# First attention of a fused transformer block, computed per query half and woven with the layer jobs

**Trace summary.** The page is one execution under the profiler, slowest core; times in us unless marked ns, Lnnn a source line. Parts: engine busy times, 40 slices in busy tenths (PEclk is TensorE's granted clock), DMA queues, the critical chain, the costliest instruction groups (busy, mean ns, idle before and its releaser), DMA issues.

```text
span 180.8 us, 4347 instructions; the slowest of 8 cores (178.6 to 180.8 us)
## 1 busy us (share of the span) xinstructions
PE 165.4 (91%) x1691; PEld 113.6 (63%) x1692; DVE 126.2 (70%) x273; ACT 116.7 (65%) x225; POOL 54.1 (30%) x105
## 2 busy tenths in 40 slices
PE   7898986889999989998999899999997998999993
PEld 6656664644554478386656587467774685777881
DVE  6999693798850221698999677896768995794042
ACT  2389510584899826365776779765977559794273
POOL 8985011010219300284026600068000284000000
PEclk9999996999999999999999999999999999999999
DMA  5786566134200000004000110000400000301000
GB/s 108 157 196 214 157 178 148 18 103 152 91 4 6 0 0 4 0 17 101 4 0 4 40 48 5 0 2 0 117 5 4 0 0 17 76 0 34 0 0 29
DMA packets 7907, 9.20 MB, mean 51 GB/s; under 512 B 1590, under 2 KB 6224, under 8 KB 7888
## 3 DMA queue, kind: packets, MB, share of 16 engines
q1 hardware_dynamic: 7488, 8.94, 18.9%
q10 hardware_dynamic: 400, 0.00, 0.1%
HBM read 4.99 MB, written 0.26 MB: 29 GB/s over the span
## 4 chain that ended last, share of the span: by engine, by line
PE 51%; ACT 14%; DVE 12%; POOL 9%; SPq 6%; issue 4%; DMA 3%; ACTq 0%; POOLq 0%
PE ps L1109 8%; PE ps L1421 7%; PE ps L1126 5%; PE ps L1355 4%; PE ps L1377 4%; SPq L475 4%; PE ps L1293 3%; PE ps L1401 3%; PE ps L1267 2%; PE ps L1465 2%; DMA kP<-part 2%; PE ps L1407 2%; SPq L546 2%; PE ps L1431 2%; DVE negm L989 1%
## 5 line engine op out<-in xcount | busy, mean ns | idle before, releaser
L694 POOL TENSOR_TENSOR pT<-pT 128x512 f32<-128x512 f32 x16 | 20.3, 1272 | 62.0 <-DVE pT L1074 57.3
L1126 PE MATMUL ps<-mean_w 128*128 128x128 f32 x180 | 27.7, 299 | 1.3 <-POOL mean_w L585 1.0
L989 DVE TENSOR_REDUCE negm<-ps 128x1 f32<-128x384 f32 (+3 forms) x56 | 24.2, 493 | 5.8 <-PE ps L1206 5.3
L1126 PEld LDWEIGHTS ps<-mean_w 128*128 128x128 f32 x180 | 25.0, 208 | 4.3 <-issue 1.9
L1109 PE MATMUL ps<-mats,pT 128*128 128x128 f32 x160 | 25.2, 281 | 0.3 <-DVE pT L1026 0.2
L798 ACT ACTIVATE pT<-ps 128x512 f32<-128x512 f32 x40 | 21.4, 596 | 4.2 <-PE ps L1277 3.8
L1109 PEld LDWEIGHTS ps<-mats,pT 128*128 128x128 f32 x160 | 17.6, 141 | 9.3 <-ACT pT L888 2.6
L1421 PE MATMUL ps<-wqkv,hT 128*128 128x512 f32 x32 | 17.1, 620 | 1.5 <-ACT hT L830 1.0
L861 ACT ACTIVATE pT<-ps 128x512 f32<-128x512 f32 x16 | 9.6, 597 | 7.0 <-PE ps L1421 6.9
L1062 DVE TENSOR_REDUCE ss<-pT 128x8 f32<-128x512 f32 x16 | 10.8, 678 | 3.8 <-ACT pT L861 3.8
L1355 PEld LDWEIGHTS ps<-v_cross,pT 128*64 128x64 f32 x128 | 8.7, 137 | 7.2 <-ACT pT L893 4.7
(11 more groups left out here) (165 smaller groups left out, 327.7 us busy)
## 6 DMA issues: line engine op xcount, KB each, us to landing
v_cross<-v_own SPq DMA_DIRECT2D x6, 260.0 KB, 3.5
wqkv<-in_wqkv SPq DMA_DIRECT2D x2, 512.0 KB
qP<-part SPq DMA_DIRECT2D x6, 128.0 KB
kP<-part SPq DMA_DIRECT2D x6, 128.0 KB
w<-in_w SPq DMA_DIRECT2D x2, 341.0 KB
wqkv<-in_wqkv SPq DMA_DIRECT2D x2, 256.0 KB
wo<-in_wo SPq DMA_DIRECT2D x2, 256.0 KB
rope<-in_rope SPq DMA_DIRECT2D x1, 512.0 KB, 7.5
```

The lines of the kernel that those rows point to most:

```text
L694: pool.tensor_tensor(r[:, u, :], t1[:, u % 2, :], t2[:, u % 2, :], ALU.add).then_inc(f_rope, 1)
L989: dve.tensor_reduce(negm[:, t, par, pair:pair + 1], bank[:, off:off + P * (t + 1)], AX.X, ALU.max, negate=True).then_inc(a_max, 1)
L1126: pe.matmul(ps[:, bank, 0:P], mean_w[:], mean_w[:], start=True, stop=True)
```

**Timings so far.**

| | us |
|---|---|
| timed runs, median (3 runs) | 183.77 |
| timed runs, lowest and highest | 181.84 and 199.63 |
| profiled execution, span of the slowest core (core 6) | 180.8 |
| profiled execution, spans of the other cores | 178.6 to 180.5 |

**Task.**

```python
x = x + attn(layernorm(x))     # 16 heads of 8, causal, rotary, bias -|i-j|/xi * gate, softmax; then @ Wo.T
x = x + ffn(layernorm(x))      # ffn: two layers of the following, on xf = layernorm(x)

def layer(x, wqkv, qs, ks, wo, lg, lb, w1, b1, w2, b2):
    q, k, v = split(shift_token(x) @ wqkv)             # 8 heads of 64
    q, k = rotary_xpos(l2norm(q) * qs, l2norm(k) * ks)
    o = local_attention(q, k, v)                       # windows of 64 look at themselves and the one before
    x = x + o @ wo
    h = layernorm(shift_token(x)) * lg + lb
    a, g = split(h @ w1 + b1)
    return x + (a * gelu(g)) @ w2 + b2
```

**Patch.** The first attention becomes two phases, one per query half. Phase 0 scores queries 0 to 255 against keys 0 to 255; phase 1 scores queries 256 to 511 against all keys. The maxima are split, turned and packed in ten pieces of one phase each (before: six pieces of all queries). The transposed scores come as 24 units (before: 20), whose exponentials are 384 or 512 columns wide; values, turn and normalization go by eight groups (phase and four heads), in the order of `VGROUPS`. Each half has its own turn of the normalized output, output projection, residual and LayerNorm. `ATT` and `STEP` are now on one axis, and one function `steps()` sorts attention and jobs into a single order per engine, with all numbers new, so steps of job 0 and of the half tail of phase 0 stand between those of phase 1. The jobs get private work space (`work`) instead of the space of `pT`; to make room, the weights of the second layer are loaded into the space of the packed queries and keys (`qkP`) after the last transposed scores. The tables `f_rot` are made on GpSimd ahead of the splitting of the maxima (before: behind it). The `keep_warm` calls in the tail (16 matmuls) and in the first job (17) are gone, those in the scores are 12 for 18. The jobs' PSUM banks are renumbered. The two table loads around the gelu are no longer written by hand.

```diff
+VGROUPS = [(0, 0), (1, 0), (0, 1), (0, 2), (0, 3), (1, 1), (1, 2), (1, 3)]
+ST_UNITS = [(vg, odd, js) for vg, (phase, g) in enumerate(VGROUPS)
+            for js in (((0, 1),) if phase == 0 else ((0, 1), (2, 3))) for odd in range(2)]
+VALUES = [(vg, j) for vg, (phase, g) in enumerate(VGROUPS) for j in range(2 * phase + 2)]
+MAX_PIECES = [(0, 0, 1), (0, 1, 1), (1, 0, 2), (0, 2, 2), (0, 4, 2), (0, 6, 2), (1, 2, 2), (1, 4, 2), (1, 6, 1), (1, 7, 1)]
-S_WARM = (2,) * 9
+S_WARM = (2,) * 6
...
+def steps():
+
+    core = [(k, name, n) for name, ks in ATT.items() for n, k in enumerate(ks)]
+    jobs = [(k, "job", j) for j, step in enumerate(STEP)
+            for k in {k for ks in step.values() for k in (ks if isinstance(ks, tuple) else (ks,))}]
+    return sorted(core + jobs)
...
-BANKS_QK, BANKS_S, BANK_T, BANK_O, BANK_G, BANK_A = (0, 1), (2, 3), 4, 5, 6, 7
+BANKS_QK, BANKS_S, BANK_T, BANK_O, BANK_G, BANK_A = (0, 1), (2, 5), 3, 4, 6, 7
...
+            def load_second_layer():
+
+                sp.wait_ge(a_st, 2 * len(ST_UNITS))
+                load_attention(1, layer1_in)
+                load_mlp(1, layer1_in)
...
-            for what, n in core_steps("scores", "turn_max", "scores_t", "values", "out"):
-                if what == "scores":
-                    a_scores(n)
...
-            keep_warm(3, TAIL_WARM)
-            pe.wait_ge(a_norm, GROUPS)
-            for half in range(2):
+            def a_oN_turn(phase):
+                pe.wait_ge(a_norm, PHASE_DONE[phase])
                 for i in range(HT):
...
-            keep_warm(1, TAIL_WARM)
-            for half in range(2):
-                ln_variance(LN_FFN + half)
-            keep_warm(10, TAIL_WARM)
+            def a_project_out(phase):
+                top = HALF * (1 - phase)
+                pe.wait_ge(a_oA, phase + 1)
+                pe.matmul(ps[:, TAIL_Y[phase], top:top + HALF], awo, oA[:, half_cols(phase)],
+                          start=True, stop=True).then_inc(a_y, 1)
...
-                        if j == 0:
-                            keep_warm((0, 0, 4, 6)[u], BANK_G)
...
-                        if j == 0 and u == 0:
-                            keep_warm(7, BANK_G)
...
-            for j, k in job_steps():
-                step(j, k)
+            for k, what, n in steps():
+                if what == "scores":
+                    a_scores(n)
+                if what == "turn_max":
+                    a_max_turn(n)
+                if what == "scores_t":
+                    a_scores_t(n)
+                if what == "values":
+                    a_values(*VALUES[n])
+                if what == "out":
+                    a_out_turn(n)
+                if what == "o_turn":
+                    a_oN_turn(n)
+                if what == "o_wo":
+                    a_project_out(n)
+                if what == "x_center":
+                    pe.wait_ge(a_x1, n + 1)
+                    ln_center(LN_FFN + n, x1T)
+                if what == "x_var":
+                    ln_variance(LN_FFN + n)
+                if what == "job":
+                    step(n, k)
```

More of the change, by code:

```diff
@@ L24 @@
 LAYERS, FH, FD = 2, 8, 64
+JOBS = [(layer, half) for layer in range(LAYERS) for half in range(2)]
 CH = FH // 2
@@ L61 @@
 S_UNITS = []
[L62 to L68, removed]
+for pair in range(PICKED):
+    S_UNITS += [((pair, 1, 0), (pair, 0, 256))]
+for pair in range(PICKED):
+    S_UNITS += [((pair, 2, 0),), ((pair, 3, 0),)]
+for pair in range(PICKED, PAIRS, 2):
+    S_UNITS += [((pair, 1, 0), (pair + 1, 1, 256)), ((pair, 0, 0), (pair + 1, 0, 128))]
+for pair in range(PICKED, PAIRS):
+    S_UNITS += [((pair, 2, 0),), ((pair, 3, 0),)]
 S_FIRST_PACKED = 3 * PICKED
@@ L124, in core_steps, with st_width, exps_before @@
-def core_steps(*names):
-    return [(name, n) for _, name, n in sorted((k, name, n) for name in names for n, k in enumerate(ATT[name]))]
-MISC = core_steps("turn_max", "out")
+def st_width(phase, j):
+    return HALF * (phase + 1) - max(HALF * phase, P * j)
+def exps_before(vg, j):
+    return 2 * sum(1 for one, _, js in ST_UNITS if one < vg or (one == vg and js[0] <= j))
+ATT = {'copy_max': (2086, 2203, 2541, 3022, 3230, 3342, 3872, 4421, 5035, 5343),
+ 'copy_out': (2861, 3558, 3711, 3973, 4211, 5317, 6070, 6419),
+ 'exp': (2586, 2623, 2685, 2721, 2916, 2964, 3048, 3095, 3157, 3193, 3269, 3305, 3386, 3423, 3485, 3521, 3623, 3659,
+         3762, 3798, 3900, 3937, 4035, 4072, 4237, 4284, 4447, 4494, 4628, 4664, 4784, 4820, 4940, 4987, 5110, 5157,
+         5368, 5405, 5554, 5591, 5678, 5725, 5874, 5922, 6096, 6132, 6236, 6272),
+ 'load': (6237,),
+ 'max_in': (2296, 2384, 2581, 3061, 3270, 3391, 3911, 4460, 5074, 5382),
+ 'max_parts': (1885, 1980, 2404, 2687, 2872, 3173, 3712, 4283, 4653, 4992),
+ 'maxima': (1757, 1810, 1863, 1916, 1968, 2015, 2061, 2121, 2180, 2227, 2273, 2333, 2427, 2486, 2609, 2642, 2675,
+            2735, 2794, 2827, 2976, 3035, 3096, 3128, 3182, 3229, 3296, 3356, 3453, 3499, 3581, 3641, 3733, 3826,
+            3873, 3932, 3992, 4038, 4152, 4212, 4326, 4372, 4521, 4581, 4650, 4696, 4861, 4920),
+ 'normalize': (2945, 3701, 3796, 4122, 4296, 5886, 6334, 6521),
+ 'o_copy': (4383, 6672),
+ 'o_turn': (4340, 6630),
+ 'o_wo': (4424, 6714),
+ 'out': (2903, 3602, 3753, 4079, 4253, 5829, 6215, 6479),
+ 'scores': (1709, 1792, 1865, 1943, 2065, 2183, 2372, 2566, 2588, 2664, 2840, 3023, 3136, 3248, 3410, 3533, 3691,
+            3775, 3946, 4015, 4213, 4468, 4607, 4812),
+ 'scores_t': (2537, 2625, 2874, 3001, 3070, 3220, 3337, 3432, 3574, 3713, 3851, 3968, 4191, 4362, 4579, 4729, 4840,
+              5042, 5244, 5495, 5610, 5807, 6001, 6187),
+ 'turn_max': (2054, 2172, 2509, 2990, 3164, 3278, 3840, 4389, 4801, 5295),
+ 'values': (2774, 2817, 3175, 3366, 3467, 3510, 3624, 3667, 3880, 3923, 4124, 4168, 4685, 4758, 4894, 5273, 5665,
+            5708, 5934, 5978, 6142, 6281, 6325, 6368),
+ 'x1': (4488, 6781),
+ 'x_center': (4536, 6828),
+ 'x_rsqrt': (4705, 7008),
+ 'x_square': (4600, 6892),
+ 'x_var': (4641, 6934)}
@@ L145 @@
-HT = NT // 2
-JOBS = [(layer, half) for layer in range(LAYERS) for half in range(2)]
-UNITS = [(i, kind) for i in range(HT) for kind in range(2)]
[L149 to L185, removed]
@@ L186, with last_maximum @@
-UNITS_DVE, UNITS_POOL = (2, 3), (0, 1)
-BANKS_QK, BANKS_S, BANK_T, BANK_O, BANK_G, BANK_A = (0, 1), (2, 3), 4, 5, 6, 7
[L191 to L195, removed]
+def last_maximum(piece):
+    phase, first, n = MAX_PIECES[piece]
+    return max(S_MAXIMA[2 * u + 1] for u, unit in enumerate(S_UNITS)
+               if any(first <= pair < first + n and t // 2 == phase for pair, t, _ in unit))
@@ new lines @@
+UNITS = [(i, kind) for i in range(HT) for kind in range(2)]
+STEP = ({'center': 8003,
+  'copy_o': (7440, 7658),
+  'copy_p': (6503, 6843, 7086, 7217),
+  'copy_qk': (5827, 5969, 6309, 6456),
+  'copy_v': (5265, 5772),
+  'cross': 5833,
+  'exp': (6369, 6562, 6793, 6957),
+  'gates': 8500,
+  'gelu': 8608,
+  'hidden': 8781,
+  'ln_rsqrt': 8197,
+  'ln_scale': 8289,
+  'ln_square': 8067,
+  'mid': 7841,
+  'midshift': 7889,
+  'next': 9030,
+  'norm': (6945, 7133, 7264, 7396),
+  'outputs': (6871, 7021, 7197, 7329),
+  'proj': (4956, 5072, 5323, 5524),
+  'proj_v': (5158, 5409),
+  'rope': (5321, 5506, 5872, 5994),
+  'rsqrt': (5513, 6028),
+  'scores': (6032, 6519),
+  'shift': 4869,
+  'shifted': (6203, 6365, 6649, 6814),
+  'sin': (5243, 5428, 5504, 5811),
+  'square': (5063, 5204, 5441, 5631),
+  'sums': (5124, 5309, 5570, 5691),
+  'turn_o': (7376, 7593),
+  'turn_p': (6435, 6651, 6977, 7149),
+  'turn_qk': (5763, 5891, 6238, 6391),
+  'unit': (5628, 5750, 6084, 6144),
+  'values': 8674,
+  'variance': 8129,
+  'w2': 8874,
+  'wo': (7505, 7732),
+  'xf': 4797},
+ {'center': 10430,
+  'copy_o': (9829, 10125),
+  'copy_p': (9219, 9369, 9526, 9653),
+  'copy_qk': (8150, 8327, 8921, 8968),
+  'copy_v': (8093, 8279),
+  'cross': 8340,
+  'exp': (8870, 9042, 9318, 9475),
+  'gates': 10839,
+  'gelu': 11021,
+  'hidden': 11120,
+  'ln_rsqrt': 10643,
+  'ln_scale': 10735,
+  'ln_square': 10523,
+  'mid': 10298,
+  'midshift': 10343,
+  'next': 11363,
+  'norm': (9437, 9606, 9841, 9973),
+  'outputs': (9328, 9504, 9719, 9906),
+  'proj': (7243, 7419, 7646, 7831),
+  'proj_v': (7917, 8173),
+  'rope': (7644, 7829, 8195, 8317),
+  'rsqrt': (7835, 8386),
+  'scores': (8390, 9044),
+  'shift': 7145,
+  'shifted': (8561, 8898, 9175, 9306),
+  'sin': (7566, 7751, 7993, 8178),
+  'square': (7350, 7526, 7753, 7961),
+  'sums': (7446, 7632, 7874, 8059),
+  'turn_o': (9765, 10058),
+  'turn_p': (9155, 9284, 9460, 9589),
+  'turn_qk': (8086, 8259, 8761, 8804),
+  'unit': (7951, 8073, 8442, 8501),
+  'values': 11013,
+  'variance': 10565,
+  'w2': 11212,
+  'wo': (10101, 10189),
+  'xf': 7100},
+ {'center': 12700,
+  'copy_o': (12214, 12366),
+  'copy_p': (11407, 11601, 11796, 12034),
+  'copy_qk': (10549, 10596, 10721, 10834),
+  'copy_v': (10017, 10414),
+  'cross': 10475,
+  'exp': (11265, 11329, 11550, 11903),
+  'gates': 13101,
```

(237 more changed lines are left out.)

409 lines of the change are left out of this document (165 added, 244 removed).

**Outcome.** New time over old: 1.094, so slower.

The changed kernel takes 199.72 us (median of 4 runs), the kernel before 182.95 us in the same comparison: a ratio of 1.094, 95% interval 1.086 to 1.101. It is 9% slower, where 7% faster had been forecast, and outside the range. Medians count every execution; ratios and comparisons between kernels leave out those in a slower state (here 199.63 us before and 208.19 us changed).

A forecast was written before the change was run, and what follows sets the result against it. TensorE's ordered stream was taken to set the pace. From 183.8 us, minus 9, 1, 1 and 2, plus 2 and 1, came 173.8, lowered to 171.5 us for a disturbed run and the 180.8 us profiled span; range 165 to 179 us.

The forecast's parts named there:

- 9 us of filler and idle time between attention and layer jobs: From 65 to 85 us on TensorE: 8.21 us of unread warm-up matmuls and 0.84 us idle could come back.
- 2 us in the scores stage: TensorE in the scores: about 1 us of 3.15 us of fillers, plus some of 1.70 us idle, could come back.
- 2 us of tighter weaving: The last two layer jobs, woven more tightly, may give 2 us more; the tail from 169 us stays one job's chain.
- 3 us for narrower work and waits: Cost of more, narrower exponentials, value matmuls and score units, 2 us, and of new waits in in-order queues, 1 us.
- TensorE's stream as the pace: Where the change acts, TensorE's ordered stream sets the pace; from 85 to 107 us it is busy 21.18 of 22.00 us.
- slow-side case: Between attention and first job: queues stall on woven steps, nothing overlaps, the 6.65 us serial chain is paid twice; 192 us.

**Why the prediction was wrong.**

**The step that failed is one the sum did not have: the ScalarE table loads.** The prediction gave back 13 us: 9 us of filler and idle time between attention and layer jobs, 2 us in the scores stage, 2 us of tighter weaving. It charged 3 us for narrower work and waits. It charged nothing for the two `preload_act_table_set` calls that the change drops around the gelu. The second of them, behind the gelu, was the main cause: with only this reload of the combined log and exp table put back, the changed kernel falls from 199.7 to 180.5 us. With only the two hand-written calls taken out of the kernel before, that kernel rises from 182.8 to 203.4 us. Table loads are 11 in the kernel before, 24 in the changed one, and 10 in the changed one with the reload; each takes 1.283 us.

The mechanism reads from the traces. Up to the first gelu the hand-loaded combined table serves Ln and Exp alike, without a load between them. Once a gelu has displaced it and nothing puts it back, loads that nobody wrote stand ahead of what comes next, and every Ln and every Exp of the alternating pair gets its own. The trace names no set; that these loads chose sets with only one of the two functions is inferred from the second load of each pair. The Trainium skill, "ScalarE: Activation LUTs", section "Table sets: the hidden batching unit", says that ln followed by exp needs one load, because `natural_log_exp_and_others` holds both. The trace agrees where that set was loaded by hand, and disagrees where the load was left to be inserted: there the pair took two loads. The same page, section "What ACT_TABLE_LOAD costs", gives about 1283 ns for the load and about 1380 ns of drain; the load's length agrees (1.283 us), while no such drain shows here: the load at 118.13 us starts 0.02 us behind the instruction ahead of it, and the activation 0.01 us behind the load.

The loads cost about their own length or more because they sit on the chain of waits: VectorE waits for the reciprocal square roots, and TensorE for VectorE. VectorE's waits for ScalarE's LayerNorm root and unit-scaling root behind 100 us (us in total, times, longest), in the changed kernel and then with the reload:

```profile
DVE oP L1037 <- ACT rstd L857: 12.6, 3, 5.7
DVE work L1221 <- ACT ss L987: 6.9, 3, 4.0
```

```profile
DVE oP L1039 <- ACT rstd L857: 5.0, 3, 3.9
DVE work L1223 <- ACT ss L989: 2.2, 3, 1.3
```

In the changed kernel TensorE works only 4.67 us of 10 between 120 and 130 us, and 8.65 us with the reload. Behind these gaps its granted clock is 0.83 from 130 to 140 us, 1.00 with the reload, so the loads cost clock as well. ScalarE's busy share of 65% in the profile before is an average; it hides that these small operations release everything behind them.

**TensorE's stream as the pace: held only once the table loads were gone.** In the changed kernel itself TensorE is idle for 31.6 of 198.0 us. With the fillers gone, the first layer job does start early. On two cores without a clock fall, the kernel before (178.6 us) and the changed one with the reload (174.5 us):

```profile
PE 165.2 (92%) x1692; PEld 112.5 (63%) x1692; DVE 126.4 (71%) x273; ACT 116.9 (65%) x225; POOL 53.7 (30%) x105
```

```profile
PE 156.7 (90%) x1705; PEld 104.5 (60%) x1706; DVE 129.4 (74%) x273; ACT 116.7 (67%) x240; POOL 57.1 (33%) x119
```

Filler matmuls are 26.7 us of the first and 15.9 us of the second. So fillers give back 10.8 us, where about 9 us had been forecast (8.2 between attention and jobs, 1 in the scores stage); real TensorE work grows from 138.5 to 140.8 us (165.2 - 26.7 and 156.7 - 15.9), 2.3 us, where 2 us had been allowed; idle time grows from 13.4 to 17.8 us (178.6 - 165.2 and 174.5 - 156.7), 4.4 us, where 1 us of new waits had been charged and the idle time was meant to shrink. The sum is the 4.1 us between the two spans. This idle term is the second miss: 4.4 us up, where 0.8 us down had been forecast in sum.

**"Tighter weaving of the last two jobs may give 2 us": it gave 0.4 us, and the second job lost 3.2 us.** The update that ends each of the four jobs starts, on the same two cores, before:

```profile
109.77 0.48 DVE L1052 SCALAR_TENSOR_TENSOR cur<-ps,b,oN 128x256 f32<-128x256 f32 x1
133.13 0.48 DVE L1052 SCALAR_TENSOR_TENSOR cur<-ps,b,oN 128x256 f32<-128x256 f32 x1 [1.44 <-PE ps L1407]
159.74 0.47 DVE L1052 SCALAR_TENSOR_TENSOR sq<-ps,b,cur 128x256 f32<-128x256 f32 x1
175.70 0.48 DVE L1052 SCALAR_TENSOR_TENSOR sq<-ps,b,cur 128x256 f32<-128x256 f32 x1 [0.79 <-PE ps L1407]
```

and in the changed kernel with the reload:

```profile
103.11 0.48 DVE L1183 SCALAR_TENSOR_TENSOR cur<-ps,b,oN 128x256 f32<-128x256 f32 x1
129.69 0.48 DVE L1183 SCALAR_TENSOR_TENSOR cur<-ps,b,oN 128x256 f32<-128x256 f32 x1 [1.45 <-PE ps L1530]
157.72 0.48 DVE L1183 SCALAR_TENSOR_TENSOR sq<-ps,b,cur 128x256 f32<-128x256 f32 x1
171.89 0.48 DVE L1183 SCALAR_TENSOR_TENSOR sq<-ps,b,cur 128x256 f32<-128x256 f32 x1 [0.79 <-PE ps L1530]
```

The first projection leads by 11.7 us (58.04 against 69.78 us). The lead is 6.7 us at the end of job 0, 3.4 at job 1, 2.0 at job 2 and 3.8 at the end. Part is the price of sharing: job 0 now runs among the attention's second half, whose residual comes at 78.39 us instead of 64.80. From the end of one job to the end of the next it is 26.6 us for 23.4 (job 1), 28.0 for 26.6 (job 2) and 14.2 for 16.0 (job 3). The last two together take 42.2 us for 42.6; all three behind job 0 take 68.8 us for 65.9, so in sum the jobs are woven less tightly. Which wait costs each of these microseconds was not isolated.

**The slow-side case did not come true.** It had the queues stall and the serial chain between attention and first job (6.65 us) be paid twice, for 192 us. With the reload the woven queues do not stall like that: with all attention steps ahead of all job steps it takes 200.6 us, 20 us more. That run also had a granted clock of 0.76 and then 0.58 between 65 and 90 us, and what share of the 20 us is clock was not separated. The 192 us were closer to the outcome by luck, for another reason. Nor was the chain of 6.65 us all latency: 2.9 us of it in the kernel before are warm-up matmuls.

**The clock was left out.** At a mean granted clock of 0.998 or more the kernel with the reload takes 174.4 us per core, the kernel before 179.3 us (averages over the cores that kept it): 4.9 us less. But every execution has cores at 0.96 to 0.98, and the slowest core, which sets the time, takes 177.0 to 180.6 us. In the profiled execution five cores fall to 0.50 behind an idle place at 29 to 31 us. The kernel before keeps 0.998 or more on 60 of 104 cores, and its falls reach 0.98. So of 4.9 us only about 2.4 to 2.8 us reach the measured time. Twelve more fillers there kept the clock on 14 of 16 cores and gave nothing in the time: such a core takes 175.6 us with them, and in the profiled execution one core fell at an earlier idle place, before 27 us, and took 178.7 us.

**What to carry to other kernels.**

Before costing a reordering, list what the diff does to engine state: on ScalarE, count table loads by line, and look at every pair of functions that alternates behind the first foreign one. Where the combined table was loaded by hand again behind each foreign function, none of these pairs had a load. A table load of 1.28 us in front of 0.2 us of work on a chain of waits cost about its full length or more here: 19 us for 18.0 us of loads. And compare TensorE by three sums (filler, real work, idle) on cores with the same granted clock: removed filler is a gain only as far as idle time does not take its place.

**What the runs showed of the hardware that was not expected.**

Where no load was written by hand behind the gelu, an alternating Ln and Exp took one load each, though a hand-written load of the combined set stood earlier in the same program: 17 loads (21.8 us) for work that three loads by hand (3.8 us) served as well. And the same program, in one execution, kept a granted clock of 0.998 on one core (174.5 us) and fell to 0.50, the lower of TensorE's two levels (1.2 of 2.4 GHz), for 6 us and more on another (179.5 us). From 27 to 31 us, before the fall, TensorE was idle for 1.60 us of 4 on the first and for 2.33 us on the second.
